# A four-layer graph and expert network on one core: the head loop's front reordered, and the experts' weight loads put ahead of a broadcast

## What was changed

In the expert stage the first loads of the loop go out before `load_row(2)`, which comes after the third of them, and `sp_pool` after the ninth; `row_tail(0)` comes behind two `rest` calls. In the head loop, the first four heads' `m_` and the keys of groups 4 to 7 stand ahead of the loop, with four pairs of `WQ` buffers and a second pair of PSUM banks; the loop starts at i = 3, with `m_(i + 1)` and burst j in iteration 4j + 3 instead of 4j + 4. The steps of heads 0 to 3 come one iteration earlier than before, and in iterations 5 to 7 the transposes and their copies stand ahead of the other steps. The values' products come behind the first burst. The load order of `Wq` and `wz_w1` is shifted to match. At the end the output tile has five buffers, and GpSimd adds tiles 0 to 2.

```diff
-        for ... in sorted([(4 * b - 1, 0, b) for b in range(32)] + [(2 * r + 6, 1, r) for r in range(64)]):
+        for ... in sorted([(4 * b - 2, 0, b) for b in range(32)] + [(2 * r + 6, 1, r) for r in range(64)]):
...
         def sp_moe(q):
-            load_row(2)
-            sp_pool(q)
             for m in range(64):
                 q.wait_ge(*w_used.of(m))
                 load(q, N_MOE + 8 + m)
+                if m == 2:
+                    load_row(2)
+                if m == 8:
+                    sp_pool(q)
...
-            row_tail(0)
             rest(0)
             rest(1)
+            row_tail(0)
...
+        def head_of(i, lag):
+            h = i - lag + 1
+            if not 0 <= h < 4:
+                h = i - lag
+                if not 4 <= h < NH:
+                    return None
+            return h
+        def at_bank(h):
+            return 6 if h in (1, 2, 3) else 2
+        def early(i):
+            return 4 < i < 8
         def burst_of(i):
-            return i // 4 - 1 if i % 4 == 0 and 4 <= i <= NH else None
+            return i // 4 if i % 4 == 3 and i < NH else None
+        def m_bank(h):
+            return 4 if h in (1, 3) else 0
...
         def a_ffn1(q):
-            for i in range(LAST + 1):
-                if 0 <= i - 6 < NH:
-                    z_(i - 6)
-                if 2 <= i + 1 < NH:
-                    piece(0, (i + 1) // 4, (i + 1) % 4)
-                if i < NH:
-                    m_(i)
+            m_(0)
+            bias_rows(0)
+            for h in range(1, 4):
+                m_(h)
+                m_high(h - 1)
+            m_high(3)
+            piece(0, 1, 0)
+            keys(1)
+            for i in range(FIRST, LAST + 1):        # FIRST = 3
+                h = head_of(i, 6)
+                if h is not None:
+                    z_(h)
+                if early(i):
+                    attT(head_of(i, 5))
+                if i + 2 < NH:
+                    piece(0, (i + 2) // 4, (i + 2) % 4)
+                r, part = (i - 6) // 2, (i - 6) % 2
+                if r == 0:
+                    piece(1, r, 2 * part)
+                    piece(1, r, 2 * part + 1)
+                h = head_of(i, 4)
+                if i == 4:
+                    softmax_exp(h)
+                if i + 1 < NH:
+                    m_(i + 1)
+                if h is not None and i != 4:
+                    softmax_exp(h)
+                if i + 1 < NH:
+                    m_high(i + 1)
...
         def pe_ffn1(q):
             for g in range(4):
                 keys(g)
-            values(2)
+            bias_rows(0)
...
+            m_(0)
+            m_(1)
+            keys(4)
+            m_(2)
+            keys(5)
+            m_(3)
+            keys(6)
+            keys(7)
-            for i in range(LAST + 1):
+            for i in range(FIRST, LAST + 1):
+                h = head_of(i, 6)
+                if h is not None:
+                    z_(h)
+                if early(i):
+                    attT(head_of(i, 5))
                 if burst_of(i) is not None:
                     burst(burst_of(i))
+                if i + 1 < NH:
+                    m_(i + 1)
+                if i == 3:
+                    values(2)
+                if i == 6:
+                    bias_rows(1)
...
+                if i == 4:
+                    values(3)
...
         def g_ffn1(q):
+            for t in range(3):
+                q.wait_ge(*o_a.of(t))
+                q.tt(X[:, t, :], X[:, t, :], OT1[:, t, :], ALU.add).then_inc(*x4_g.up(t))
...
         def v_ffn1(q):
             for t in range(T5):
                 q.wait_ge(*o_mm.of(t))
-                if t >= 2:
-                    q.wait_ge(*x4_done.of(t - 2))
-                q.stt(OT1[:, t % 2, :], PS[0:P, 2 + t, :], r5[:, t:t + 1], OB[:, :], ALU.mult, ALU.add).then_inc(*o_v.up("b", t))
-                if t:
-                    add(t - 1)
-            add(4)
+                q.stt(OT1[:, t, :], PS[0:P, 2 + t, :], r5[:, t:t + 1], OB[:, :], ALU.mult, ALU.add).then_inc(*o_v.up("b", t))
+            for t in range(3, T5):
+                q.wait_ge(*o_a.of(t))
+                q.tt(X[:, t, :], X[:, t, :], OT1[:, t, :], ALU.add).then_inc(*x4_done.up(t))
```

More of the change, by code:

```diff
@@ L214, in program @@
         order = {}
-        for _, kind, b in sorted([(4 * b - 1, 0, b) for b in range(32)] + [(2 * r + 6, 1, r) for r in range(64)]):
+        for _, kind, b in sorted([(4 * b - 2, 0, b) for b in range(32)] + [(2 * r + 6, 1, r) for r in range(64)]):
             order[(kind, b)] = len(srcs)
@@ L1780, in program @@
         CB = [at(f"CB{k}", [P, 4 * L], f32, after("KCL") + 1600 * k) for k in range(2)]
-        KCF = at("KCF", [128, NG, L], f32, after("KCL"))
         assert after("CB1") <= RAWO
@@ L1803, in program @@
         VCL = at("VCL", [L, 1024], f32r, after("VCH"))
+        WQ += [[at(f"WQ{k}{p}", [128, 512], f32r, VO + 2048 * (2 * (k - 2) + p)) for p in range(2)] for k in (2, 3)]
         ATH = at("ATH", [L, NP], f32r, after("VCL"))
@@ L1808, in program @@
         ZL = at("ZL", [128, 4, NP], f32r, after("ZH"))
+        KCF = [at("KCF0", [128, 4, L], f32, after("KCL")), at("KCF1", [128, 4, L], f32, after("ZL") - 1600)]
         KBR = at("KBR", [1, 2048], f32, WSO)
@@ L1823, in program @@
         OB = at("OB", [P, D], f32, CTO)
-        OT1 = at("OT1", [P, 2, D], f32, after("OB"))
-        assert after("OT1") <= after("KCL")
+        OT1 = at("OT1", [P, T5, D], f32, VO)
         RZ = at("RZ", [128, NP], f32, after("KCL"))
@@ L1831, in program @@
         H1L = at("H1L", [128, 8, NP], f32r, XO)
-        SQT = at("SQT", [128, 2, NP], f32, VO)
+        SQT = at("SQT", [128, 2, NP], f32, after("OT1"))
         SQS = at("SQS", [128, NP], f32, after("SQT"))
-        assert after("SQS") <= ZO
         ln3 = dict(xs=sm(5), nm=sm(5), rs=sm(5))
@@ L1852, in program @@
         m_mm, m_v, m_hi, m_lo = count("m_mm"), count("m_v"), count("m_hi"), count("m_lo")
+        m_first = count("m_first")
         lg_mm, lg_v, exp_a, sm_v = count("lg_mm"), count("lg_v"), count("exp_a"), count("sm_v")
@@ L1859, in program, with low_of @@
         o_mm, o_v, o_g, o_a, x4_done = count("o_mm"), count("o_v"), count("o_g"), count("o_a"), count("x4_done")
+        x4_g = count("x4_g")
         kvw = [RAW[slot_of(N_KV + c)] for c in range(4)]
         hv = ((0, 374), (374, 625))
-        at_parts = ((2, 0, 500), (3, 500, 625))
+        at_parts = ((0, 0, 500), (1, 500, 625))
         FT_BANK = (5, 6, 7, 0, 1)
         VMIN = 1e-29 / D
+        def low_of(h):
+            return m_first.of(h) if h < 4 else m_lo.of(h)
         def four(ap):
@@ L1872, in bl, with m_psum, wq @@
             return ap.unsqueeze(2).broadcast_to([P, T5, L])
-        def m_psum():
-            return PS[:, 0:2, 0:8 * L // 2].rearrange("p b (k w l) -> p b k w l", k=2, w=2)
+        def m_psum(h):
+            return PS[:, m_bank(h):m_bank(h) + 2, 0:8 * L // 2].rearrange("p b (k w l) -> p b k w l", k=2, w=2)
         def m_sbuf(h):
             return MF[h % 2][:, :, :].rearrange("p (b k) l -> p b k l", b=2)
+        def wq(h):
+            return WQ[h if h < 4 else h % 2]
         def piece_parts(kind, b, k):
@@ L1882, in piece_parts @@
             if kind == 0:
-                return raw, WQ[k % 2][0][:, :], WQ[k % 2][1][:, :]
+                return raw, wq(4 * b + k)[0][:, :], wq(4 * b + k)[1][:, :]
             w = WS[2 + b % 2] if kind == 1 else W2[b]
             return raw, w[0][:, 512 * k:512 * k + 512], w[1][:, 512 * k:512 * k + 512]
-        LAST = NH + 7
+        FIRST, LAST = 3, NH + 7
+        def head_of(i, lag):
[9 more added lines that the diff above has]
+            return 4 < i < 8
         def burst_of(i):
-            return i // 4 - 1 if i % 4 == 0 and 4 <= i <= NH else None
+            return i // 4 if i % 4 == 3 and i < NH else None
+        def m_bank(h):
+            return 4 if h in (1, 3) else 0
         def wz_bank(m, half):
@@ L1912, in sp_ffn1 @@
             q.dma(KBR[:, :], row("L1_ffn_Wkv_b")).then_inc(s_kb, 16)
-            q.wait_ge(*kv_mm.of("V", 2))
-            load(q, NFIRST + 2)
             q.wait_ge(*kc_hi.of("rows", 0))
+            q.wait_ge(*kc_lo.of(0))
             q.dma(crow[0:64, :].rearrange("(g h) l -> h g l", g=4), CR[:, :, :]).then_inc(s_cr, 16)
@@ L1918, in sp_ffn1 @@
             rows_of(q, 0)
+            rows_of(q, 1)
+            q.wait_ge(*kv_mm.of("V", 2))
+            load(q, NFIRST + 2)
+            q.wait_ge(*kv_mm.of("V", 3))
+            load(q, NFIRST + 3)
             q.wait_ge(*ws_lo.of(0, 0, 3))
             load(q, NFIRST + 4)
-            q.wait_ge(*kv_mm.of("V", 3))
-            load(q, NFIRST + 3)
             q.wait_ge(*kc_hi.of("rows", 1))
@@ L1925, in sp_ffn1 @@
             q.wait_ge(s_cr, 32)
-            rows_of(q, 1)
             for n in range(NFIRST + 5, len(srcs)):
@@ L1930, in sp_ffn1 @@
                     rows_of(q, b - 1)
-                if kind == 1 and b == 62:
```

(195 more changed lines are left out.)

## The program it belongs to

```python
# experts: each takes its best 93 of 625 tokens
h  = gelu(einsum('ecd,edh->ech', xg, w1) + b1[:, None, :])      # 8 x 93 x 2048
of = zeros.at[sel_idx].add((einsum('ech,ehd->ecd', h, w2) + b2[:, None, :]) * sel_w[..., None])
...
# attention to pooled keys and values; G = 8, H = 16, DQK = DV = 128, L = 100
q  = (xn @ Wq_w + Wq_b).reshape(b, s, G, H, DQK)
kv = xn @ Wkv_w + Wkv_b;  k, v = kv[..., :1024], kv[..., 1024:]
w  = silu(k @ aw1_w + aw1_b) @ aw2_w + aw2_b
w  = (softmax(w, -1) / s + softmax(w, -2) / L) / 2
kc = einsum('bsd,bsl->bld', k, w).reshape(b, L, G, DQK);  vc = ...   # the same of v
att = softmax(einsum('bsghd,blgd->bghsl', q, kc) * DQK ** -0.5)
z  = einsum('bghsl,blgd->bsghd', att, vc).reshape(b, s, 16384)
h1 = silu(l2norm(z) * g1 @ wz_w1 + wz_b1)                       # 625 x 1024
out = silu(l2norm(h1) * g2 @ wz_w2 + wz_b2)
```

## The kernel as it stood

| | |
|---|---|
| Median of three runs | 2200.32 us (2196.48 to 2202.28) |
| Profiled execution: its own time, its span | 2200.64 us, 2198.6 us |
| TensorE matmul busy | 2122.9 us, 97% of the span |
| VectorE busy | 1509.0 us, 69% |
| ScalarE busy | 1127.4 us, 51% |
| GpSimd busy | 855.7 us, 39% |
| Chain that ended last, by engine | PE 89%, ACT 4%, DVE 4%, DMA 1%, issue 1% |
| Mean granted TensorE clock | 0.974 of full speed |

### Profiler output for the unedited kernel

The page is one execution under the profiler, slowest core; times in us unless marked ns, Lnnn a source line. Parts: engine busy times, 40 slices in busy tenths (PEclk is TensorE's granted clock), DMA queues, the critical chain, the costliest instruction groups (busy, mean ns, idle before and its releaser), DMA issues.

```text
span 2198.6 us, 36208 instructions
## 1 busy us (share of the span) xinstructions
PE 2122.9 (97%) x13402; PEld 1975.6 (90%) x13402; DVE 1509.0 (69%) x3183; ACT 1127.4 (51%) x3011; POOL 855.7 (39%) x688
## 2 busy tenths in 40 slices
PE   8888899999879999999999999999999999999998
PEld 7766566668669999999999999999999999999997
DVE  8736788864346777776677777677767667777776
ACT  4534556642435555554555554455555445555554
POOL 0000000000234555554455555455555545555551
PEclk9888999999979999999999999999999999999999
DMA  6000788870121112221111222111121211112110
GB/s 211 1 20 4 248 277 279 278 259 5 43 66 62 62 62 78 88 79 64 62 62 62 88 78 81 62 62 63 62 99 67 81 62 62 62 63 100 63 43 24
DMA packets 85688, 197.42 MB, mean 90 GB/s; under 512 B 5938, under 2 KB 10322, under 8 KB 85512
## 3 DMA queue, kind: packets, MB, share of 16 engines
q1 hardware_dynamic: 85512, 195.12, 26.1%
HBM read 193.75 MB, written 1.35 MB: 89 GB/s over the span
## 4 chain that ended last, share of the span: by engine, by line
PE 89%; ACT 4%; DVE 4%; issue 1%; DMA 1%; POOL 0%; SPq 0%; DVEq 0%; POOLq 0%; ACTq 0%
PE PS L54 80%; PE PS L53 5%; PE PS L57 4%; ACT HW L88 1%; ACT GT L88 1%; ACT HS L88 0%; DMA X<-in_x 0%; DVE JU L66 0%; DMA RAW<-in_L_ffn_w 0%; DVE OHs L68 0%; ACT EE L88 0%; POOL SM L60 0%; DVE SM L107 0%; DVE OHd L69 0%; DVE M L75 0%
## 5 line engine op out<-in xcount | busy, mean ns | idle before, releaser
L54 PE MATMUL PS<-ZH,WS 128*128 128x314 f32 x4096 | 946.8, 312 | 0.0
L54 PEld LDWEIGHTS PS<-ZH,WS 128*128 128x128 f32 x4096 | 691.9, 189 | 0.0
L54 PE MATMUL PS<-ZL,WS 128*128 128x314 f32 x2048 | 625.7, 306 | 0.0
L60 DVE TENSOR_TENSOR ACC<-ACC,PS 128x314 f32<-128x314 f32 x1008 | 476.4, 477 | 197.0 <-PE PS L54 187.1
L54 PEld LDWEIGHTS PS<-ZL,WS 128*128 128x128 f32 x2048 | 387.8, 189 | 0.0
L60 POOL TENSOR_TENSOR WS<-RAW,WS 128x512 fp32r<-128x512 f32 x256 | 327.4, 1300 | 109.3 <-ACT WS L88 109.2
L60 POOL TENSOR_TENSOR ML<-MF,MH 128x400 fp32r<-128x400 f32 x128 | 134.2, 1049 | 413.2 <-ACT MH L88 413.1
L60 POOL TENSOR_TENSOR ZS<-ZS,ZQ 128x628 f32<-128x628 f32 x128 | 198.7, 1552 | 234.9 <-ACT ZQ L88 234.9
L88 ACT ACTIVATE ZH<-PS,g1T 128x628 fp32r<-128x628 f32 x128 | 100.6, 786 | 321.4 <-PE PS L54 321.4
L88 ACT ACTIVATE EE<-EE,SM 125x100 f32<-125x100 f32 x640 | 233.4, 375 | 13.8 <-DVE SM L68 11.0
L88 ACT ACTIVATE MF<-PS 128x400 f32<-128x400 f32 x128 | 64.6, 505 | 319.6 <-PE PS L53 319.6
(11 more groups left out here) (336 smaller groups left out, 3738.1 us busy)
## 6 DMA issues: line engine op xcount, KB each, us to landing
RAW<-in_L_ffn_wz_w SPq DMA_DIRECT2D x66, 1024.0 KB, 6.1
RAW<-in_L_ffn_w SPq DMA_DIRECT2D x64, 1024.0 KB, 7.8
RAW<-in_L_ffn_Wq_w SPq DMA_DIRECT2D x32, 1024.0 KB, 5.3
CB<-c_rows SPq DMA_DIRECT2D x32, 195.3 KB
RAW<-in_L_gnn_W SPq DMA_DIRECT2D x4, 1024.0 KB, 8.7
RAW<-in_L_ffn_Wkv_w SPq DMA_DIRECT2D x4, 1024.0 KB, 5.3
RAW<-in_L_ffn_Wk_T SPq DMA_DIRECT2D x2, 1024.0 KB, 5.2
WB<-w_rows SPq DMA_DIRECT2D x6, 305.2 KB
```

Of the source, the lines that this page charges most:

```text
L54: return self.q.matmul(o, l, r, start=start, stop=stop)
L60: return Nothing() if self.q is None else self.q.tensor_tensor(out=o, in0=a, in1=b, op=op)
```

## Expected

TensorE, 97% busy, was taken to bound the kernel, so only stretches where it idles or runs at 1.2 GHz could give time. Expert stage 9 plus head loop's front 12 made 21 us, 2200.3 to 2179; range 2168 to 2190.

## Measured

About level: a run takes 0.34% less time than it did.

The changed kernel takes 2192.19 us (median of 7 runs, 2190.48 to 2196.35), the kernel before 2200.32 us (7 runs). The ratio is 0.9966, interval 0.9954 to 0.9978: 8 us faster, where 21 us were forecast.

A forecast was written before the change was run, and what follows sets the result against it.

The forecast's parts named there:

- the expert stage's term: Expert stage: expert 1's first weight load goes earlier, filling TensorE's idleness in 231 to 246 and keeping its clock up; 9 us gain.
- The head loop's front: Head loop, 622 to 646 us: second burst after three one-head iterations, not four, and the others shorter; 12 us gain.
- the three iterations between the bursts: Head loop's front: one iteration saved (8 us), earlier transposes shorten each other by 1 to 2 us, about 4 us.
- the earlier first burst: Head loop's front: burst 0 starts earlier, about balanced by the value products put behind it.
- the strongest way to the other side: Head loop: new ScalarE and GpSimd order makes TensorE wait about 1 us at each of 32 bursts, about 2211 us; slower 0.04.
- The tail: Kernel's end: the last product on TensorE still sets the last tile; gain under 0.5 us.
- Faster by over 0.3%: Whole kernel: the case that it gets faster by more than 0.3%, chance 0.93.

## Looking back

### Why the prediction was wrong

The kernel became faster, as forecast, but by 8 us and not by 21.

**Main cause: the expert stage's term, 9 us of gain forecast, was a loss.** The prediction followed the first weight load of expert 1: free to go 6 us earlier, landing before TensorE runs dry. That much happened, and ScalarE no longer waited for a load. The failed step was that it counted only what the move let through and put nothing for what it held back: the broadcast of the third expert's row, 305 KB, is now issued behind three 1 MB loads and a 188 KB bias broadcast. It landed 13.75 us after its issue, at 238.93. In the kernel before it was issued at 222.57 and used, without a wait, at 228.81, 6.2 us later (VectorE's timeline before):

```profile
228.81 0.86 DVE L66 TENSOR_SCALAR_CACHE_REDUCE JU<-WB,WM 125x625 f16<-125x625 f32 x1
```

VectorE has that row's rank work ahead of expert 0's last gelu split, so it stood for 11.8 us, ScalarE behind it for 10.7 and TensorE for 11.6. With the old order of the loads put back in the changed kernel the time fell from 2192.2 to 2186.0 us; with the new order alone in the kernel before it rose from 2200.5 to 2205.1 us. The two isolate the same cause from both sides: 4.5 to 6 us lost.

**The size of the term was about right, once the row was out of the way; that rests on one profiled execution.** With the broadcast sent after the second load, and the gelu ahead of the rank tiles on VectorE, the stretch from expert 0's first product to the last layer's pooling product was 349.46 us, against 357.05 before: 7.6 us, of the 9 forecast. The whole kernel took 2182.64 us, 17.0 less than the kernel before, of the 21 forecast; the stretch up to expert 0's first product was 2.7 us longer in the profiled execution. TensorE was busy 14.2 of the 15 us from 231 to 246 at full clock, where before it had been busy 8.3 and mostly at half. Moving all the rank work behind the gelu with the row still as late also kept TensorE busy there, 14.2 of 15 us, and the kernel took 2187.3 us. So what hurt was not the loads' traffic in itself, but one late transfer that an engine running in order meets early.

**The head loop's front: right in mechanism and nearly in size, 12 us forecast, 13.4 measured.** Counted from the pooling product, the second burst began at 75.0 us before and at 62.0 after. Of these 13.0 us, 5.9 had been won when the first burst began (30.24 against 24.33), 1.6 within it (its clock no longer dipped), and 5.6 between the bursts, although there the value products now fill 4.6 us that had stood ahead of the first burst. The prediction had 12 us from the three iterations between the bursts, and the earlier first burst balanced by the value products put behind it. Read that way the iterations gave 5.6 + 4.6 = 10.2 us, and the first burst's 5.9 less the 4.6 of the products another 1.3. The iterations were shorter as forecast: one head's transposes followed the last one's by 7.9 to 8.4 us before and by 5.7 to 7.0 us after. That the sum came so near is in part luck, as the 1.6 us of clock within the first burst were not in it. The stretch from the pooling product to the sum of squares was 1598.6 to 1598.9 us in every kernel with the new loop and 1611.8 to 1612.0 with the old one, so the strongest way to the other side that was named, a wait of 1 us at each of 32 bursts, did not come.

**The tail: forecast under 0.5 us, measured none.** The sum of squares was 13.45 us from the end before and 13.80 after. GpSimd's adds took three tiles off VectorE, and the last tile still starts when its product on TensorE is ready.

**Chances and range.** Faster by over 0.3% got 0.93, and the ratio 0.9966 lies just on that side, while its interval reaches to 0.9978, across that line. The range began at 2168 and ended at 2190, and missed, because no rival had the broadcast late, though the diff shows it moved behind three loads, and the kernel before shows the DMA engines at 1.04, with 359 GB/s, in 231 to 236 us once such loads are out.

### What to carry to other kernels

When transfers are reordered in a full queue, price the one that is put back as well as the one let through: list who reads it, and what else stands behind that reader on its own engine. A small transfer that an in-order engine needs early goes ahead of the big ones; here one or two loads ahead of it still cost its reader less than 2 us of waiting, and three with a bias broadcast 10 to 12 us. Or its reader's work goes behind work that others wait for. And compare segments between marks that both kernels share: here a 13 us gain and a 5 us loss would otherwise have looked like one gain of 8.

### What the runs showed of the hardware that was not expected

The row's broadcast, 305 KB to 125 partitions, is under a third of a 1 MB load, and yet it was slow to move, and very slow in the changed kernel. The trace keeps every DMA packet with its start, duration and size. The row's are the only ones of 2,500 bytes in the stretch, 125 of them, one for each partition, so they can be followed (us):

| Issued ahead of the row | Issue to first packet | First to last packet | Its packets in flight at once (mean) |
|---|---|---|---|
| Nothing (the kernel before) | 0.9 | 3.9 | five |
| One load | 2.4 | 4.9 | five |
| Two loads | 3.5 | 3.6 | five |
| Three loads and the bias broadcast (the changed kernel) | 5.3 | 7.8 | three, then two |

So the wait for the first packet grew by 1.1 to 1.8 us with each step of the table, but the rest of the step to the changed kernel, 4.2 of some 6 us, lies in the moving itself. In the changed kernel 75 packets, three fifths of the row, had started by 234.3 us, three at a time, and the other 50 went two at a time from 234.6 to 238.3. The two other kernels with three loads and the bias broadcast ahead (the new order alone in the kernel before, and the rank work moved behind the gelu) show the same, three and then two, in 7.5 and 7.1 us. The bias broadcast of expert 0, sent in the kernel before at 191.07 when the queue was all but empty, put its 94 packets through two at a time, in 3.8 us. That fits one reading: the row moves in five streams, the bias broadcast in two, and those two are among the row's five, so that two fifths of the row stood behind it. The third load would then be the smaller part of the step from 7.6 to 13.8 us. No run moved the bias broadcast alone, so this is read from packets and not isolated. The loads issued behind the row shared the DMA engines with it: from 234 to 239 us, when the changed kernel waited for the row alone, 267 GB/s moved.

The Trainium skill, "DMA: Bandwidth & Descriptors", section "Why a DMA increments its semaphore by 16 and not by 1", has a transfer spread over the largest number of DMA engines up to 16 that divides the outer dimension of both its sides. For this row's 125 partitions that is 5 engines of 16, and 16 for a 128-partition load. The trace agrees for the row, with its five packets in flight at once. An estimate by that page: 61 KB on each of those five, about as much as a 1 MB load puts on each of its sixteen (64 KB). So the small row is no quicker to move than a load: it took 3.9 us in the kernel before, where 1 MB at the 382 GB/s of the changed kernel's 222 to 226 us would take 2.7 us, an estimate.
